# A two-block transformer kernel: the second weight set is loaded and set up earlier, rotation sums and shifts go partly to GpSimd, first maxima are spread, first batches are ordered anew

## What was changed

Project 0: the score matmuls and maxima of batch 0 are taken two in each half of steps 4 to 7, so the first stack is awaited one batch later; four maxima of batch 1 are taken at the head of attend. For batches 4 to 7 the sum of the rotation products is GpSimd's, and the product of each batch's shift is GpSimd's in both projections; GpSimd also makes the first copy of the values in step 3 of a projection. The second w_qkv and tables are loaded when project 0 is done with the first, their columns are put in order during attend, and VectorE's set-up of them stands in output 0. In ffn 0, ffn 1, project 1 and gate 1 batch 1 is normalised (in ffn and project 1 also turned) earlier than before. The first DMA of the activations brings two batches, the Gelu table is called up at the start, and some loops are unrolled.

```diff
-        def early_firsts(b):
-
-            if b == NB:
-                return range(2 * (NB - 3), 2 * PAIRS + 4)
-            return range(2 * (b - 3), 2 * (b - 2)) if b >= 3 else ()
+        def early_firsts(b, half):
+
+            first = 4 * (b - NB // 2) + 2 * half
+            return range(first, first + 2) if NB // 2 <= b < NB else ()
+
+        def summed_late(r, b):
+
+            return r == 0 and b >= NB // 2
...
...
                 if r == 1:
 
-                    sp.wait_ge(x_ready, 2 * NB + START)
+                    sp.wait_ge(vg_done, NB)
+                    sp.wait_ge(reordered, KT * KT * 2)
+                    sp.wait_ge(multiplied, 3 * NB)
+                    sp.wait_ge(summed, NB)
                 s = (in_att, in_att1)[r]
                 sp.dma_start(wqkv[:], a[f"L{r}_attn_w_qkv"].rearrange("(k p) n -> p k n", p=P)).then_inc(s, 16)
+                for which in range(2):
+                    sp.dma_start(tables[:, which], a["c_tables"][r, which]).then_inc(s, 16)
+
+            def output_weights(r):
...
             fill_stacks(0)
             if ("gate", 0) in schedule:
 
+                attention_weights(1)
                 sp.wait_ge(exp_done, 8 * NB)
                 sp.dma_start(causal, a["c_causal"]).then_inc(in_causal, 16)
-                attention_weights(1)
+                output_weights(1)
 
                 sp.dma_start(gatew[0], gatew_d).then_inc(in_gatew, 16)
...
...
+            def spread_max(r):
+
+                pe.wait_ge(maxed, r + 1)
+                nc.tensor.matmul(bank(7 - 2 * r)[:, 0:P], ones[:], diagonal[:], start=True, stop=True).then_inc(spread, 1)
...
...
                         wait(pe, gelu_done, n * 4 + (q - 3))
+                        if isinstance(b, int) and b == 0 and q == 2:
+                            turn(l * NB + 1, 1)
...
                     if preceding(b):
                         down(b - 1, 1 - p, 0)
-                    if following(b):
+                    if following(b) and not (isinstance(b, int) and b == 0):
                         turn(b + (l * NB + 1), 1 - p)
...
+                def firsts(b, half):
+
+                    for f in early_firsts(b, half):
+                        for i in range(2):
+                            first_half(0, f, i, 6)
+
                 def step(b, p):
                     if r == 0:
-                        if b == 3:
+                        if b == NB // 2:
                             stack_landed(pe, 0, 0)
-                        if b == NB:
-                            stack_landed(pe, 0, 1)
-                        for f in early_firsts(b):
-                            for i in range(2):
-                                first_half(f // 16, f % 16, i, 6)
+                        firsts(b, 0)
...
-                    if following(b):
+                    if r == 0:
+                        firsts(b, 1)
+                    if following(b) and not (r == 1 and b == 0):
                         turn(b + (l * NB + 1), 1 - p)
                     if present(b):
                         heads(b, p, 1)
                         if r == 1:
                             tokens(wg, 0, b * 2 + (NB + 1), p)
+                    if r == 1 and b == 0:
+                        turn(l * NB + 1, 1)
...
-                wait(pe, max_done, 2 * PAIRS + 4)
+                wait(pe, max_done, 2 * PAIRS)
                 turn_max(0, 0)
+                stack_landed(pe, 0, 1)
+                for f in range(4):
+                    for i in range(2):
+                        first_half(1, f, i, 0)
...
                         for j in range(TT):
                                 m = nc.tensor.matmul(bank((6, 1)[r] + p, TT, D)[:, j, :], xT[:, p, k, j * P:(j + 1) * P],
                                                      wproj[:, k, :], start=(k == 0), stop=(k == KT - 1))
                         m.then_inc(out_done, 1)
-                pipeline(pe, step)
+                    if r == 0 and b == 3:
+                        spread_max(1)
+                unrolled(step)
...
                         gelu(b, p, 0)
+                        if isinstance(b, int) and b == 0:
+                            parts(l * NB + 1, 1)
                         gelu(b, p, 1)
                         if r == 0 and isinstance(b, int) and b == 0:
...
+                    if r == 1 and b == NB:
+                        nc.scalar.activation(sc(29), ident[:, 0:1], ACT.Sqrt)
                     if preceding(b):
                         high(b - 1)
                     if present(b) and r == 1:
                         keep(silug, ACT.Silu, b, b * 2 + (NB + 1))
+                    if r == 1 and b == 0:
+                        keep_turned(l * NB + 1, 1)
                     if after_next(b):
                         normalise(b + 2, p)
...
 
+                statistics(0, 0, 0)
+                moments(0, 0, 0)
                 dve.wait_ge(totalled, 1)
                 threshold(bank(7)[:, 0:1])
+                normalise(0, 0, 0)
                 quantize_w1(0)
-                low()
+                statistics(0, 1, 1)
+                moments(0, 1, 1)
+                low(0, 0)
                 quantize_w1(1)
+                normalise(0, 1, 1)
+                quantize_w1(2)
+                quantize_w1(3)
...
-                quantize_w1(3)
+                low(1, 1)
                 V.tensor_scalar(b2h[:], b2h[:], 0.5, None, ALU.mult).then_inc(halved, 1)
-
-            def second_setup(lo, hi):
-
-                if lo == 0:
-                    dve.wait_ge(totalled, 2)
-                    threshold(bank(6)[:, 0:1])
-                for q in range(lo, hi):
-                    quantize_w2(q)
+                dve.wait_ge(totalled, 2)
+                threshold(bank(6)[:, 0:1])
...
+
+            def centre_values():
+
+
+                wv = wqkv[:, :, 2 * D:].rearrange("p k (h d) -> p k h d", h=H)
+                ws, wm = (t[:].rearrange("p (k h) -> p k h", k=KT) for t in (wsum, wmean))
+                link(V.tensor_reduce(ws, wv, AX.X, ALU.add))
+                link(V.tensor_scalar(wm, ws, -1.0 / HD, None, ALU.mult))
+                V.tensor_tensor(wv, wv, wm.unsqueeze(3).to_broadcast([P, KT, H, HD]), ALU.add).then_inc(values_centred, 1)
...
-                        low(b + 1, 1 - p)
-                        second_setup(3, FT // 2)
+                        quantize_w2(0)
+                        quantize_w2(1)
                     if after_next(b):
                         ahead = [(l, b + 2)]
                     else:
                     for norm_l, norm_b in ahead:
                         statistics(norm_l, norm_b, p)
                         moments(norm_l, norm_b, p)
+                    if first and r == 1:
+                        low(1, 1)
                     if present(b):
                         gelu_low(b, p, 0)
+                    if first and r == 0:
+                        quantize_w2(2)
+                        quantize_w2(3)
                     for norm_l, norm_b in ahead:
                         normalise(norm_l, norm_b, p)
-                    if following(b) and not (first and r == 0):
+                    if following(b) and not first:
                         low(b + 1, 1 - p)
                     if present(b):
                         gelu_low(b, p, 1)
                     if preceding(b):
                         add(b - 1, 1 - p)
-                    if isinstance(b, int) and b == 5:
-                        attention_setup(r)
-                    if isinstance(b, int) and b == NB - 1:
-                        scale_tables(r)
+                    if r == 0 and isinstance(b, int) and b == 5:
+                        attention_setup(0)
+                    if r == 0 and isinstance(b, int) and b == NB - 1:
+                        scale_tables(0)
                 pipeline_by_two(dve, step)
 
...
-                dve.wait_ge(multiplied, n * 3 + 3)
-                V.tensor_tensor(turn1[:, p], turn1[:, p], turn2[:], ALU.add).then_inc(summed, 1)
+                if not summed_late(r, b):
+                    dve.wait_ge(multiplied, n * 3 + 3)
+                    V.tensor_tensor(turn1[:, p], turn1[:, p], turn2[:], ALU.add).then_inc(summed, 1)
...
                     if after_next(b):
-                        steps = 2 * (b + r * (NB - 2))
                         statistics(l, b + 2, p)
                         moments(l, b + 2, p)
-                        V.tensor_scalar(shift[:, p, :], mv[:, p, :, 0], -1.0, None, ALU.mult).then_inc(shift_step, 1)
+                        V.tensor_scalar(shift[:, p, :], mv[:, p, :, 0], -1.0, None, ALU.mult).then_inc(negated, 1)
                     if r == 0:
-                        for f in early_firsts(b):
-                            maxima(f // 16, f // 16, f % 16, f % 16 + 1, 6)
-                    if after_next(b):
-                        dve.wait_ge(shift_step, steps + 1)
-                        dve.wait_ge(rstd_ready, b + l * NB + 3)
```

(133 more changed lines are left out.)

47 lines of the change are left out of this document (11 added, 36 removed).

## The computation

```
def ffn(x):    h = gelu(x @ ternary(w1).T + b1);  return h @ ternary(w2).T + b2
               # ternary(w): clip(round(w / mean|w|), -1, 1)
def attn(x):   q, k, v = split(x @ w_qkv0);  q, k = rope(q), rope(k)
               return softmax(q k^T / 4) v @ w_proj0
def retain(x): q, k, v = split(x @ w_qkv1);  q, k = xpos(q), xpos(k)
               y = groupnorm((q k^T / 4 * decay) v);  return (silu(x @ w_g) * y) @ w_proj1
def gate(x):   i = argmax(x @ gate_w.T + gate_b);  row = vector_pool[min(i, 624), 16]
               return where(i == 625, x, row)
x = x + 0.5 * ffn(norm(x));  x = x + attn(norm(x))
x = x + 0.5 * ffn(norm(x));  x = x + 0.5 * gate(norm(x))
x = x + retain(norm(x));     x = x + 0.5 * gate(norm(x))
```

## Baseline

| | |
|---|---|
| time, median of three | 642.45 us (640.23 to 642.52) |
| profiled execution: its own time, its span | 639.21 us, 637.4 us |
| busy: PE, DVE, ACT, POOL | 84%, 77%, 53%, 34% of the span |
| mean granted TensorE clock | 0.953 of full |
| chain that ended last, by engine | PE 52%, DVE 26%, issue 12%, ACT 3% |
| one maximum (DVE, L1285, 128 of them) | 684 ns |
| one split on GpSimd (L1633, 128x1024) | 2130 ns |
| output 0, 260 to 290 us: busy PE, DVE, POOL | 26.37, 11.96, 0.72 us |
| output 0: from one batch's matmuls to the next | 2.16 to 2.17 us |
| project 1: last projection matmuls | start 471.10, 1.74 us |
| gate 0, 370 to 400 us: busy PE, DVE | 25.75, 28.43 us |

### One profiled run, no edit

How to read it: one execution, slowest core, us unless ns; L and a number is a source line. 1 busy time by engine, 2 the same in 40 slices (tenths; PEclk the granted TensorE clock), 3 DMA queues, 4 the chain that set the end, 5 groups by cost and what they waited for, 6 DMA issues and landing times.

```text
span 637.4 us, 12990 instructions
## 1 busy us (share of the span) xinstructions
PE 535.6 (84%) x4504; PEld 387.6 (61%) x4504; DVE 490.5 (77%) x1117; ACT 336.8 (53%) x556; POOL 219.6 (34%) x218
## 2 busy tenths in 40 slices
PE   1689997995899998995998988869997988788882
PEld 1478786772444444484887855558884655576551
DVE  3988868898888888147789689956654899857995
ACT  4567743341777777725776345434434565523452
POOL 2232513235300000002224177513422366643772
PEclk9799999897899999999999999989995999999997
DMA  8600002466100000004000011104655000010222
GB/s 290 218 2 1 1 21 68 106 158 174 27 1 3 1 2 2 6 0 173 1 0 2 1 34 43 41 17 111 153 135 131 4 1 2 3 40 9 75 91 90
DMA packets 41841, 35.61 MB, mean 56 GB/s; under 512 B 3392, under 2 KB 38592, under 8 KB 41792
## 3 DMA queue, kind: packets, MB, share of 16 engines
q1 hardware_dynamic: 40256, 30.75, 17.0%
q0 software_dynamic: 1536, 4.20, 2.3%
HBM read 16.06 MB, written 2.10 MB: 28 GB/s over the span
## 4 chain that ended last, share of the span: by engine, by line
PE 52%; DVE 26%; issue 12%; ACT 3%; DMA 2%; POOL 2%; DVEq 1%; SPq 1%; ACTq 0%; POOLq 0%
PE ps L615 7%; PE ps L487 7%; PE ps L541 7%; PE ps L473 7%; PE ps L550 5%; PE ps L767 4%; PE ps L518 4%; DVE found L1484 3%; PE ps L443 2%; DVE top L1476 2%; PE ps L591 2%; DVE mx L1285 2%; PE ps L715 2%; PE ps L645 2%; DVE work L1390 1%
## 5 line engine op out<-in xcount | busy, mean ns | idle before, releaser
L1581 POOL TENSOR_TENSOR rstd<-ve,powers 128x2 f32<-128x2 f32 x48 | 37.9, 790 | 229.2 <-DVE ve L1194 228.2
L1285 DVE TENSOR_REDUCE mx<-ps 128x2 f32<-128x512 f32 x128 | 82.3, 684 | 7.9 <-PE ps L518 6.4
L939 ACT ACTIVATE work<-ps,small 128x1024 f32<-128x1024 f32 x64 | 71.0, 1115 | 21.2 <-PE ps L652 20.4
L615 PE MATMUL ps<-work,vaug 128*32 128x256 f32 (+1 forms) x1024 | 71.3, 376 | 11.8 <-DVE vouts L1363 7.1
L473 PE MATMUL ps<-late 128*128 128x256 f16 x512 | 64.7, 289 | 17.1 <-DVE late L1222 10.7
L473 PEld LDWEIGHTS ps<-late 128*128 128x128 f16 x512 | 51.7, 103 | 28.8 <-issue 19.3
L845 ACT ACTIVATE stacks<-ps,b1s 128x256 f32<-128x256 f32 x128 | 51.6, 468 | 30.1 <-PE ps L473 29.6
L541 PE MATMUL ps<-turned_x,wqk 128*128 128x256 f32 x256 | 63.9, 396 | 0.0
L487 PE MATMUL ps<-late,stacks 128*128 128x256 f16 x512 | 60.7, 273 | 1.6 <-DVE stacks L1231 1.6
L1231 DVE SCALAR_TENSOR_TENSOR stacks<-stacks,small 128x1024 f16<-128x1024 f32 x32 | 48.9, 1529 | 14.6 <-ACT stacks L853 14.5
L443 PE MATMUL ps<-ident,turned_x 128*128 128x128 f32 x192 | 30.3, 281 | 32.7 <-DVE turned_x L1202 17.5
(11 more groups left out here) (138 smaller groups left out, 1125.3 us busy)
## 6 DMA issues: line engine op xcount, KB each, us to landing
stacks<-ropes SPq DMA_DIRECT2D x128, 128.0 KB, 2.8
table<-in_c_tables SPq DMA_DIRECT2D x4, 512.0 KB, 7.5
out_x<-x SPq DMA_DIRECT2D x8, 256.0 KB, 2.2
x<-in_L_attn_x SPq DMA_DIRECT2D x1, 1792.0 KB, 12.5
wqkv<-in_L_attn_w_qkv SPq DMA_DIRECT2D x2, 768.0 KB, 6.8
stacks<-in_w1T SPq DMA_DIRECT2D x1, 1024.0 KB, 4.9
stacks<-in_w2T SPq DMA_DIRECT2D x1, 1024.0 KB, 7.0
vouts<-in_gatewT SPq DMA_DIRECT2D x1, 626.0 KB, 7.4
```

The source lines that it names most:

```text
L615: m = nc.tensor.matmul(to[32 * g:32 * g + 32, cols], vaug[:, p, j, h, :], rhs, start=(j == 0), stop=(j == TT - 1), tile_position=(0, 32 * g))
L939: nc.scalar.activation(probs[:, q % 2, j], ps[:, 2 + 2 * j:4 + 2 * j, :].rearrange("p a (b n) -> p (a b) n", b=2), ACT.Exp, scale=sc(S_SCA ...
L1285: V.tensor_reduce(mx[:, p, j, 8 * e + pair:8 * e + pair + 2], bank(base + e, 2, T), AX.X, ALU.max).then_inc(max_done, 1)
```

## A guess before measuring

Neither TensorE (84% busy) nor VectorE (77%) was taken to bound everything; the change acts at stage seams. Terms 10 - 2 + 4 - 1.5 + 5 + 4 + 4 + 1 = 24.5 us gave 618 us, range 606 to 632.

## Timing with the edit

Faster: a run takes 3.5% less time than it did.

The changed kernel takes 618.12 us, the median of four executions (616.83 to 619.56); the kernel before took 641.34 us in the same series. The ratio is 0.9649, 95% interval 0.96 to 0.9698: 3.5% faster, 23.2 us by the medians. The profiled executions took 639.21 us before and 618.28 us after. Executions that a much lower granted clock made over 1.5% longer than the fastest of their kernel are left out of the ratios.

The account below looks back on a forecast made before the run.

Parts of the forecast that it names:

- TensorE stands at the seams between stages: Whole kernel: TensorE, steady inside stages, stands at seams behind chains through VectorE, GpSimd and DMA; the change acts there.
- forecast 10 us less and 2 us more in attention: First projection: 10 us saved from the 8.2 us stretch and the end maxima, less 2 us for four maxima heading attention.
- the 8.2 us between a batch's end at 126.95 us and the score matmuls at 135.18: First projection: TensorE resumes behind VectorE's products, shift and maxima; the change should take most of this 8.2 us.
- The 4 us forecast for maxima that leave the end: First projection's end: about six of ten maxima at 0.68 us each leave it, saving 4 us.
- the charge on the output stage: First output stage: set-up moved from the second FFN costs 1.5 us, as VectorE idles there more than half the time.
- A stall of this stage: First output stage: set-up stalls its 2.2 us beat; with GpSimd's sums in the way, about 647 us; chance of slower 0.04.
- the gap and the slow group that it named: Second FFN's end: the 2.74 us gap goes and 32 matmuls fall from 5.32 us to 3.65, 4 us saved.
- Second projection: forecast 5 us: Gate to second projection: with batch 1 normalised inside the gate loop, 5 us of the 8 us are gained.
- The 8 us from 420.51 to 428.53 us: Gate to second projection: 8 us lie between the end of the first heads and the next transposes.
- the 2 us charged to it: Gate loop: VectorE's own bound, it takes on some 2 us by normalising batch 1.
- Retention: forecast 4 us: Retention: first value product waits for a GpSimd copy starting 8.8 us after the last projection's end; copied early, 4 us saved.
- The starts and the last gate: Starts of both FFNs with batch 1 ahead save 2 us each; the last gate saves 1 us.

## Afterwards

### Why the prediction was right in the sum and wrong in several terms

The forecast was 618 us; 618.12 was measured. The step that TensorE stands at the seams between stages behind short chains of other engines, and that the change shortens those waits, held. The sizes of the terms did not all hold, and two were read from the wrong place. Their errors cancelled in part: by stages the profiled runs differ by 20.9 us where 24.5 had been summed. That the time came out within 0.2 us of the forecast is luck.

**The main cause, stated outright.** The time came from waits of TensorE at the seams and from the half-clock stretches behind them: of the 20.9 us, TensorE's idle time gave 12.6, and the same 4504 matmuls took 8.3 less (535.6 to 527.3 us) as the mean granted clock rose from 0.953 to 0.972. Three small moves show it when each is taken back alone. With GpSimd's first copy of the values put back at the head of retention the kernel took 627.07 us, 9.0 more. With batch 1 of the second projection normalised at the head of that stage again it took 627.92 us, 9.8 more, of which 6.7 lie in that projection and 2.9 in retention, where the clock fell too. With the two-column product of the shift back on VectorE it took 624.88 us, 6.8 more. They do not add up, and two of them are not enough by themselves: the kernel before with only the shift's product and the copy moved took 634.16 us, where the kernel before took 637.92 in the same series. Why a move is worth less there than it costs when it is taken back was not settled.

**First projection: forecast 10 us less and 2 us more in attention, measured 6.2 less and 1.05 more.** The step that failed is the 8.2 us between a batch's end at 126.95 us and the score matmuls at 135.18, most of which the spread maxima and the later wait for the first stack, with GpSimd's shift and sums, were to take away. That is a stretch of the chain, which runs through VectorE there, and no wait: TensorE worked through 6.8 us of it and stood for 1.43. Its timeline in the kernel before has both waits in brackets:

```profile
131.46 1.89 PE L541 MATMUL ps<-turned_x,wqk 128*128 128x256 f32 x8
134.58 0.39 PE L518 MATMUL ps<-stacks 64*128 64x256 f16 x2 [1.22 <-DVE mx L1285]
135.18 0.39 PE L518 MATMUL ps<-stacks 64*128 64x256 f16 x2 [0.21 <-DVE mx L1285]
```

Nor did the spread pay for itself. With the maxima put back at the end, and the stack awaited one batch earlier again, the time is 618.72 us, against 618.12; the two stages move by +1.05 and -0.98. The 4 us forecast for maxima that leave the end came to 3.0 us there, of which 2.0 came back earlier in the projection and 1.0 in attention.

What the stage cannot do without is the move of the shift's product, which the forecast named but gave no price of its own. In the kernel before four of its six products took VectorE 1.69 to 2.05 us each while a GpSimd subtraction of 2.12 us ran, and ended with it. With the product back on VectorE project 0 took 72.25 us instead of 64.36. The product on GpSimd did not make the whole 6.2 us: in the kernel before with it and the copy alone moved, project 0 fell by 2.6 us. How the rest divides between GpSimd's sums and the clock is open. The Trainium skill says in "SBUF — State Buffer", section "SBUF: two separate sides", that VectorE and GpSimd share a pair of ports as an exclusive lock that is held for a whole instruction, for VectorE with two operands in SBUF too while GpSimd reads SBUF. By that rule the small product waits for the large subtraction; the trace agrees (2.00 us against 0.15 where GpSimd does nothing beside it).

**Second FFN and first output stage: forecast 6 us less and 1.5 us more, measured 4.87 less and 4.45 more.** The step that failed is the charge on the output stage, where VectorE's idle time was taken as room. The scaling of the tables stands ahead of the normalisation that the next stage needs. VectorE's timeline in the changed kernel:

```profile
281.46 1.29 DVE L1204 TENSOR_SCALAR table<-table,small 128x2048 f32<-128x2048 f32 x1
```

TensorE's timeline there, first of the changed kernel, then of the kernel before:

```profile
284.74 0.81 PE L456 MATMUL ps<-ident,turned_x 128*128 128x128 f32 x4 [3.22 <-issue]
285.35 3.43 PE L792 MATMUL ps<-wproj,turned_x 128*128 128x256 f32 x8
```

```profile
288.54 0.63 PE L443 MATMUL ps<-ident,turned_x 128*128 128x128 f32 x4 [1.45 <-issue]
289.00 1.89 PE L767 MATMUL ps<-wproj,turned_x 128*128 128x256 f32 x8
```

TensorE idles 3.22 us ahead of the next stage's transposes instead of 1.45, and the last eight matmuls then take 3.43 us instead of 1.89; about 1.0 us more is lost in the batches ahead, behind VectorE's set-up. A stall of this stage was among the ways in which the forecast said its sum could fail, and it came true. With the set-up back in the second FFN output 0 took 19.62 us and the FFN 67.24: together 1.7 us less than with the move. Of the FFN's 4.87 us the set-up's absence is thus 3.24, where the forecast had 4; the gap and the slow group that it named came back with the set-up, so this step held. The other 1.6 us may be the new order of the first batches, which was not tried by itself.

**Second projection: forecast 5 us, measured 5.81.** That batch 1's normalisation holds TensorE up here was right: with it put back the stage took 69.13 us. The size is luck. The 8 us from 420.51 to 428.53 us that the forecast read as the hole are a stretch of the chain in which TensorE stood for 2.54 us, ahead of batch 2's transposes. The wait for batch 1 came earlier, 4.21 us ahead of 416.74 us, and eight matmuls behind it took 3.26 us instead of 1.89. Both waits together fell from 6.75 to 2.55 us. The gate loop, which took on the normalisation, did not grow (47.72 to 47.66 us); the 2 us charged to it were not paid.

**Retention: forecast 4 us, measured 7.29.** The mechanism was right, the size was off. The wait ahead of the first value products fell from 3.79 to 1.37 us, 2.4 us; the clock made most of the rest. Before, the first five groups of 16 value products took 1.46 to 1.51 us each, in the changed kernel the first twelve 0.86, and the granted clock of the 30 us from the first score matmul on went from 0.72 to 0.94. With the copy put back it fell to 0.66. The forecast had no term for the clock here. The Trainium skill describes, in "TensorE: Matmul & The Clock Gate", section "HAM oscillation — how this bites in real kernels", how waits for a DMA between bursts of matmuls send TensorE back to its half clock each time. Here the waits of 3.79 and 3.80 us, behind a GpSimd copy, agree with it in both kernels that have them.

**The starts and the last gate: forecast 2 us and 1 us, measured 1.39 and 0.76.** These two were not tried by themselves, nor were GpSimd's sums, its first copy for attention and the earlier load of the weights.

### What to carry to other kernels

Price a wait of TensorE with the matmuls that follow it at half clock: read the next groups' durations, not only the gap. A stretch of the chain that runs through another engine is not a wait of TensorE: take the wait from TensorE's own timeline (1.43 us of 8.2, and 2.54 of 8.0 here). A two-column product on VectorE can cost as long as the GpSimd instruction that runs beside it; look for small operations whose duration is far over their usual one and end with another engine's, and let that other engine do them. Idle time of an engine in a stage is no room for work that is put ahead of what the next stage waits for.

### What the runs showed of the hardware that was not expected

Behind a wait of 1.37 us at the head of retention TensorE kept its full clock in some profiled executions and not in others. With this wait (1.36 to 1.37 us), the changed kernel ran no group of the first twelve slowly, the one with the shift on VectorE none, the one with the maxima at the end two (1.32 and 1.34 us), the one with batch 1 late four (1.16 to 1.51) and the one with the set-up in the FFN ten of the first eleven. That is worth up to 11.2 us of retention (71.88 against 83.06, the latter in an execution of 628.12 us), and part of the gain hangs on it; what decides it stays open.

Work on GpSimd lengthened VectorE's small operations in new places too: in the changed kernel a small operation on 128x2 elements took 1.40 us at 125.11 us instead of 0.17, and a subtraction of maxima 2.34 us at 147.70 us, each ending within 0.05 us of one of the sums that had been moved to GpSimd, which take 2.34 to 2.35 us.

If TensorE's clock has only its two levels, 1.2 and 2.4 GHz, the mean of 0.953 means about 60 us of the span at half clock before, and 0.972 about 35 us after (twice the missing share, times the span). That is an estimate, and idle time counts in it.
